# Selective-scan layers: two thirds of the change to modes moved from VectorE (DVE) to GpSimd

**Trace summary.** How to read it: one execution, slowest core, us unless ns; L and a number is a source line. 1 busy time by engine, 2 the same in 40 slices (tenths; PEclk the granted TensorE clock), 3 DMA queues, 4 the chain that set the end, 5 groups by cost and what they waited for, 6 DMA issues and landing times. The chain is left out here.

```text
span 4861.4 us, 41332 instructions
## 1 busy us (share of the span) xinstructions
PE 3077.9 (63%) x12610; PEld 2219.2 (46%) x12610; DVE 3633.4 (75%) x3356; ACT 1503.6 (31%) x2609; POOL 1688.8 (35%) x1110
## 2 busy tenths in 40 slices
PE   7676672735667657848749748756775607655554
PEld 6455552524445535626537536544553506332332
DVE  7999996268878868878778878887886771656554
ACT  5454441143433333334333343343333320000000
POOL 0000000046555555555455545554555660000000
PEclk9888886867878878979879878877887858555555
DMA  6546452264586476567568467647546744999999
GB/s 279 227 185 248 179 233 88 80 177 113 133 216 163 123 196 175 147 172 197 129 168 218 125 159 207 158 125 211 158 122 174 188 77 139 420 423 423 423 423 398
DMA packets 253388, 996.95 MB, mean 205 GB/s; under 512 B 16704, under 2 KB 85824, under 8 KB 238864
## 3 DMA queue, kind: packets, MB, share of 16 engines
q1 hardware_dynamic: 172960, 654.67, 37.1%
q0 software_dynamic: 46448, 189.13, 19.6%
q10 hardware_dynamic: 33792, 151.00, 7.5%
HBM read 640.54 MB, written 184.32 MB: 170 GB/s over the span
## 5 line engine op out<-in xcount | busy, mean ns | idle before, releaser
L1169 DVE TENSOR_TENSOR_SCAN st<-dA,work_ps 128x1152 f32<-128x1152 f32 x384 | 980.6, 2554 | 204.9 <-DMA odd<-st 63.5
L811 PE MATMUL mm_ps<-us,wring 128*128 128x288 f32 x3072 | 776.4, 414 | 549.1 <-DVE us L1179 527.1
L974 ACT ACTIVATE dA<-xy,neg_a 128x256 f32<-128x256 f32 x1536 | 651.8, 497 | 983.2 <-DVE st L1169 914.8
L811 PEld LDWEIGHTS mm_ps<-us,wring 128*128 128x128 f32 x3072 | 592.7, 194 | 730.1 <-DVE us L1179 359.4
L763 POOL TENSOR_TENSOR st<-st,bc 128x1152 f32<-128x1152 f32 x288 | 793.8, 2756 | 306.8 <-DVE st L1169 306.4
L811 PE MATMUL mm_ps<-hid,wring 128*128 128x288 f32 x2304 | 604.5, 423 | 106.2 <-DVE zs L1194 67.0
L370 PE MATMUL sums<-xb,st_con 128*128 128x288 f32 x2048 | 534.5, 426 | 204.8 <-DMA xb<-x_dram 204.8
L811 PEld LDWEIGHTS mm_ps<-hid,wring 128*128 128x128 f32 x2304 | 455.7, 199 | 251.8 <-issue 76.6
L370 PEld LDWEIGHTS sums<-xb,st_con 128*128 128x128 f32 x2048 | 409.5, 201 | 329.3 <-issue 211.1
L1364 DVE TENSOR_TENSOR xa<-xa,acc 128x1152 f32<-128x1152 f32 x256 | 336.6, 1350 | 267.4 <-DMA xa<-x_dram 252.8
L1155 DVE TENSOR_TENSOR work_ps<-bc,work_ps 128x1152 f32<-128x1152 f32 x384 | 521.2, 1357 | 8.1 <-DVE work_ps L1150 1.3
(11 more groups left out here) (158 smaller groups left out, 3815.7 us busy)
## 6 DMA issues: line engine op xcount, KB each, us to landing
xb<-x_dram SPq DMA_DIRECT2D x64, 2304.0 KB, 14.0
xa<-x_dram SPq DMA_DIRECT2D x64, 2304.0 KB, 48.8
out_dram<-xa ACTq DMA_DIRECT2D x64, 2304.0 KB, 35.4
wring<-outw_dram SPq DMA_DIRECT2D x128, 768.0 KB, 5.2
xy<-st POOLq DMA_DIRECT2D x144, 576.0 KB, 5.5
odd<-st POOLq DMA_DIRECT2D x144, 576.0 KB, 5.5
wring<-inp_dram SPq DMA_DIRECT2D x96, 768.0 KB, 4.3
wring<-pe_dram SPq DMA_DIRECT2D x48, 1024.0 KB, 5.3
```

What stands on the lines that cost most here:

```text
L811: ins = pe.matmul(mm_ps[:, k, 0:TOK], lhs(n), rhs(n), start=(n == 0), stop=(n == ksteps - 1))
L974: ins = act.activation(v, d, func, bias=bias, scale=neg_a[:, h, a:a + 1])
L1169: dve.tensor_tensor_scan(st[:, n % NST, :], dA[:, n % NDA, :], drive_ps, 0.0, ALU.mult, ALU.add).then_inc(scanned, 1)
```

**Old kernel.**

- time, median of three: 4874.87 us
- profiled execution, its time / its span: 4863.11 us / 4861.4 us
- DVE busy: 3633.4 us (75%)
- PE busy: 3077.9 us (63%)
- GpSimd (POOL) busy: 1688.8 us (35%)
- ScalarE (ACT) busy: 1503.6 us (31%)
- mean granted clock of TensorE: 0.775

**Reference program.**

```python
xp = x.reshape(B, C, 3, H // 3, 3, W // 3).mean(axis=(3, 5))
tok = xp.reshape(B, C, 9).transpose(0, 2, 1) @ pe_w + pe_b      # 9 tokens an image, C=2048 -> 768
h = layernorm(tok) * ln_g + ln_b
xs, z = split(h @ in_w)                                          # 768 -> 2 x 1536
xc = silu(conv3_over_tokens(xs) + conv_b)
d, Bp, Cp = split(xc @ xproj_w)
delta = softplus(d @ dtproj_w + dtproj_b)
s_t = exp(delta_t * A) * s_(t-1) + delta_t * Bp_t * xc_t         # 16 states a channel; the last layer has 1 + delta_t * A
y_t = sum over states (s_t * Cp_t) + xc_t * D_param
y = y * silu(z)
out = resize(y @ out_w, (3, 3) -> (24, 12), bilinear)
```

**Modification.**

```diff
@@ -561,7 +561,7 @@
     yhat_ready = sem("yhat_ready")
     cgrp_sum = sem("cgrp_sum")
     sp_steps = sem("sp_steps")
-    own_d, own_a = sem("dve_own"), sem("act_own")
+    own_d, own_a, own_p = sem("dve_own"), sem("act_own"), sem("pool_own")
 
     ident = con[:, C_ID:C_ID + P]
     LAST = LAYERS * HALVES - 1
@@ -751,6 +751,7 @@
         def _(pool):
 
             half = NS // 2 * TOK
+            pool.wait_ge(con_full, 16)
 
             def weigh(s, h, n):
 
@@ -785,6 +786,28 @@
                 pool.wait_ge(y_skipped, s * KI + m + 1)
                 pool.tensor_tensor(u, u, zs[:, m % NZ, :], ALU.mult).then_inc(gated, 1)
 
+            o = Order(pool, own_p)
+            en = con[:, C_EN:C_EN + T].unsqueeze(1).broadcast_to([P, MT * HB, T])
+
+            def sums_only(src, dst):
+
+                o.done(pool.tensor_tensor(dst(0), src(0), src(2), ALU.add))
+                o.done(pool.tensor_tensor(dst(1), src(0), src(2), ALU.subtract))
+                o.wait()
+                o.link(pool.tensor_tensor(dst(2), dst(0), src(1), ALU.subtract))
+                o.done(pool.tensor_tensor(dst(2), dst(2), src(1), ALU.subtract))
+                o.link(pool.tensor_tensor(dst(0), dst(0), src(1), ALU.add))
+
+            def modes(t, g):
+
+                pool.wait_ge(gated, t.s * KI + (g + 1) * MT)
+                some = slice(g * MT * TOK, (g + 1) * MT * TOK)
+                uv, tmp = us[:, t.h, some], xy[:, t.h, some]
+                sums_only(along_x(uv, MT * HB), along_x(tmp, MT * HB))
+                sums_only(along_y(tmp, MT * HB), along_y(uv, MT * HB))
+                v = uv.rearrange("p (b t) -> p b t", t=T)
+                o.done(pool.tensor_tensor(v, v, en, ALU.mult))
+
             def run(t):
                 if t.here is not None:
                     for n in range(STEPS):
@@ -793,8 +816,10 @@
                             add(t.s, t.h, n)
                         elif n > 0:
                             gate(t, n // NQ - 1)
+                        if n % (MT * NQ) == 1 and n > 1:
+                            modes(t, n // (MT * NQ) - 1)
                     gate(t, KI - 1)
-            each_slot(run, pool.Fori)
+            each_slot(run, lambda a, b: o.loop(a, b, HALVES * (GROUPS - 1) * 11))
 
         @block.tensor
         def _(pe):
@@ -1041,7 +1066,7 @@
             def back_step(t, s, h, n):
 
                 if n == YHAT_STEP:
-                    modes(s, h, GROUPS - 1)
+                    last_modes(s, h)
                 for j in on(n - 1, BACK_STEP):
                     c, k = j // JC, t.bank("out", j)[0]
                     if j % JC == 0:
@@ -1168,25 +1193,20 @@
                 dve.wait_ge(driven, s * STEPS + n + 1)
                 dve.tensor_tensor_scan(st[:, n % NST, :], dA[:, n % NDA, :], drive_ps, 0.0, ALU.mult, ALU.add).then_inc(scanned, 1)
 
-            def modes(s, h, g):
-
-                dve.wait_ge(gated, s * KI + (g + 1) * MT)
-                some = slice(g * MT * TOK, (g + 1) * MT * TOK)
+            def last_modes(s, h):
+
+                dve.wait_ge(gated, (s + 1) * KI)
+                some = slice((KI - MT) * TOK, KI * TOK)
                 uv, tmp = us[:, h, some], xy[:, h, some]
                 to_modes(dve, o, along_x(uv, MT * HB), along_x(tmp, MT * HB))
                 to_modes(dve, o, along_y(tmp, MT * HB), along_y(uv, MT * HB))
-                if g == GROUPS - 1:
-                    dve.tensor_tensor(images(uv), images(uv), en, ALU.mult).then_inc(yhat_ready, 1)
-                else:
-                    o.done(dve.tensor_tensor(images(uv), images(uv), en, ALU.mult))
+                dve.tensor_tensor(images(uv), images(uv), en, ALU.mult).then_inc(yhat_ready, 1)
 
             def run(t):
                 s, h = t.s, t.h
                 for n in range(STEPS):
                     if t.here is not None:
                         recurrence(s, h, n)
-                        if n % (MT * NQ) == MODES_STEP and n > MT * NQ:
-                            modes(s, h, n // (MT * NQ) - 1)
                         for m in on(n - 2, Z_STEP):
 
                             dve.wait_ge(z_tanh, s * KI + m + 1)
@@ -1201,7 +1221,7 @@
                         for g in range(1, GROUPS):
                             if n == DT_STEP[g * MT] + 3:
                                 step_sizes(s, h, g)
-            per = 5 + 4 + 2 + 7 + 2 + KI + KI + 9 * (KI // MT) - 1
+            per = 5 + 4 + 2 + 7 + 2 + KI + KI + 8
             each_slot(run, lambda a, b: o.loop(a, b, HALVES * per))
 
 
```

**Estimate beforehand.** DVE was taken to bound the eight middle slots of about 378 us, though not alone. Six full slots gaining 8 to 9 us each, about 50 us, and end slots about nothing, less a few us, gave 4825 us, from 4780 to 4875.

**Outcome.** The kernel now needs 0.56% more time.

The changed kernel took 4893.70 us (median of ten runs, 4873.84 to 4897.20), the kernel before 4866.97 us (ten runs): a ratio of 1.0056, 95% interval 1.0037 to 1.0075. It is slower by about 27 us; the forecast was 4825 us.

The account below looks back on a forecast made before the run.

Parts of the forecast that it names:

- DVE is relieved of sixteen transforms, about 138 us: In the eight slots, two mode transforms a slot leave DVE, each counted as 8.6 us; sixteen are 138 us.
- The 211 us that the forecast gives to the waits for output products: In the slots, DVE waits for PE in the output products, 211 us in all.
- A stall of 13 to 14 us: GpSimd's eleven new operations, ten at about 1.0 us plus 2.6 us, after the adds of steps 17 and 33.
- The first site, steps 17 to 24, gains 4 us at scan 21 and 2 at scan 22: After step 17 in full slots, scan 21 starts about 4 us earlier and scan 22 about 2 us earlier.
- The second site gains 7 of 8.6 us: After step 33, DVE's longer steps hide the stall better, so 7 of the 8.6 us are gained.
- First and last slot give nothing together: In each end slot one of two sites loses 5 us; together the two slots give about nothing.
- A few us of contention: GpSimd's operations lengthen DVE's operations with two SBUF operands, costing a few us back.
- The way to the slower side: Strided operands make GpSimd's stall 20 us, scans 21 and 22 come 2 to 4 us later; about 4905 us; slower 0.13.

**Why the prediction was wrong.**

**The main cause.** GpSimd's transform of the first group, one block of 14.5 to 16.8 us after step 17 of the slot, delays the multiplication and the accumulating DMA that empty a state buffer. With a block the scan of step 21 started 33.2 to 39.5 us after that of step 17; with the transforms left out on both engines these four steps take 24.0 to 29.7 us. So DVE, freed of its own transform, stands and waits: the scans of steps 18 to 24 wait 115.7 us in the eight slots for accumulating DMAs, 2.7 before, and DVE's idle time in steps 17 to 24 went from 30.2 to 141.1 us. Its busy time fell by only 56.4 us, and so the stretch grew from 485.5 to 540.3 us. With the first group alone moved to GpSimd the kernel took 4908.7 us against 4854.0 (ratio 1.0111), with the second alone 4838.6 (0.9972). Broken into five pieces between the steps, the same operations took 4848.1 us (0.9983), and the wait ahead of the scan fell from 344.0 to 244.6 us, where it is 239.4 with no transform at all.

**DVE is relieved of sixteen transforms, about 138 us: near, and partly by luck.** The forecast took one transform of 8.6 us for all; in the kernel before they took 8.7 to 12.5 us each, 157.4 in all. DVE's busy time fell by 134.9 us, since other operations of DVE took longer. With both groups left out and nothing put in their place the kernel took 4749.8 us, 104 us less than before, so most of the relief was worth having; at the first site only 29.5 us in the eight slots (485.5 to 456.0), since there DVE's idle time grew from 30.2 to 64.5 us and its busy time fell by 64.1 us, for 83.7 us of transforms. The 211 us that the forecast gives to the waits for output products in the slots are too many as well: 121.8 of them lie between the first scan and the last. No term of the sum used them.

**A stall of 13 to 14 us: too small.** It was 16.1 to 16.8 us in twelve of the sixteen blocks and 14.4 to 14.6 in four, one of them in the slot that the forecast had read. The ten operations of 384 elements took 1.02 to 2.12 us in the mean, by line, 1.33 over all, where 1.0 was counted for each; one of them took 1.38 us in the slot that was read and 2.98 us in another, beside an operation of DVE.

**The first site, steps 17 to 24, gains 4 us at scan 21 and 2 at scan 22, in every full slot, and with the second site this makes 8 to 9 us a slot: this step failed.** The six full slots became 3.4 us shorter together, where 50 were forecast: 37.7 us lost at the first site, 37.3 gained at the second, the rest elsewhere. The chain was followed the right way (block, multiplication, issue, landing, scan 21), but in one slot, where GpSimd began step 18 at once, and was then used for all. In that slot and one other it held: counted from scan 17, scan 21 came 3.6 and 3.3 us earlier than before, scan 22 2.2 and 2.0. In the other four full slots scan 21 came 0.8 to 8.7 us later than before and scan 22 2.3 to 7.2, as GpSimd, behind its gate and a DMA, entered the block 3.2 to 6.1 us after the end of scan 18, where in the two it did so 0.1 us before, and the block was 2 us longer. And the sum stopped at scan 22. Between scans 22 and 23 DVE's small operations with two SBUF operands now stand beside GpSimd's: the four subtractions of the group mean, 1.25 us together before, took 4.41. The block is not the cause of this part, as they take 4.35 to 4.41 us too with the transforms left out on both engines; it goes against the gain from relieving DVE. By step 24 every slot had lost, 1.7 to 10.8 us, and the slot that was read lost least.

**The second site gains 7 of 8.6 us: right as far as it went.** Steps 33 to 40 became 5.1 to 7.0 us shorter in the first seven slots. The four steps behind the block take 30 to 32 us there anyway, close to the 33 us that the block needs. GpSimd is then behind until the end of the slot (37.3 us busy for 30.3 in steps 40 and on), but that this costs much is not shown: in the six full slots the end grew by 1.2 us together. The first slot gained 6.3 us at the second site and lost 6.9 at its end; it loses 8.1 there too when only the first group is moved, and the cause stays open.

**First and last slot give nothing together: wrong.** They lost 7.3 and 19.4 us, 26.7 together, more than the 22.2 us by which the profiled execution after is longer than the one before. The first lost 8.8 us at the first site, and 6.9 at its end. The last slot, with little else for DVE to do, waits 15.36 us for the buffer at the first site and loses at both sites, 8.3 and 8.8 us, where one loss of 5 us was counted.

**A few us of contention: right in total for what GpSimd's new operations add, too small for the change.** DVE was busy 6 us longer than with the transforms left out. It is small only since DVE mostly stands idle during the block. But the kernel without the transforms pays the price of the four subtractions too: in the whole kernel these took 10.0 us before, 32.1 after and 31.9 with the transforms left out. With the block moved to after step 29, where DVE has no wait for the buffer, it was 58.7 us in steps 24 to 33, and DVE's operations on 576 elements took 3.04 us for 0.76. The Trainium skill, "SBUF — State Buffer", section "SBUF: two separate sides", says that DVE and GpSimd share a pair of ports as an exclusive lock, which a DVE operation with two SBUF inputs takes against a GpSimd operation that reads SBUF, and that the loser is blocked for the whole instruction. The trace agrees: the DVE operation of 3.04 us ended 0.6 us after the GpSimd operation of 2.87 us that had started just before it.

**The way to the slower side** was named rightly, a stall that delays scans 21 and 22, but put at 20 us of stall. 14.4 to 16.8 us were enough, because GpSimd enters most blocks later than in the single slot that was read.

**What to carry to other kernels.**

Work moved to an engine that is 35% busy is not free if that engine is a link in a loop with few buffers: compare the longest uninterrupted stretch that it adds, plus the chain to the release of the buffer, with the time that the consumer needs until it wants that buffer, and do it in every kind of iteration, the lightest above all. Here breaking the block up took the added wait away. But then look which operands the two engines share, since the busy time of the other engine may grow: here it was 85.5 us longer than with the work left out, and the kernel came out 6 us faster than before in place of 104. Leaving the work out on both engines gives the ceiling (104 us here) against which either is to be judged.

**What the runs showed of the hardware.**

The same GpSimd work cost about the same by two different mechanisms. In steps 24 to 33, the first group's block put after step 25 added 67 us over the kernel without transforms: 42 of idle time on DVE, 25 of longer operations. Put after step 29 it added 62 us: 3 of idle time and 59 of longer operations. Moving a block away from a buffer wait brought it next to operations with two SBUF operands.

DVE's two largest operations with one operand in PSUM were not lengthened: the multiplication into PSUM took 1357 ns in the mean and the scan 2554 ns before and after, and none of their 384 executions differs from that by more than 0.02 us. The operation of 288 elements with two SBUF operands, which ends in PSUM as well, took up to 3.72 us before, 3.67 after and 5.00 with the transform in pieces, for 0.46 when undisturbed.
